# Turning the next chunk's blocks in pairs between the channels of a depthwise convolution

**Trace summary.** One profiled execution on the slowest core, in us unless ns is written; L12 is line 12 of the kernel. 1 busy time (PEld: TensorE's weight loads), 2 busy tenths in 40 slices (PEclk: granted clock), 3 DMA queues, 4 the chain that ended last, 5 costly groups with the idle time before them and its releaser, 6 DMA issues.

```text
span 1661.9 us, 31393 instructions
## 1 busy us (share of the span) xinstructions
PE 1613.5 (97%) x13233; PEld 1125.9 (68%) x13233; DVE 1507.9 (91%) x2006; ACT 958.7 (58%) x1151; POOL 182.3 (11%) x186
## 2 busy tenths in 40 slices
PE   4999999999998999999999999999999999999997
PEld 4999899999984555555555555555555555555554
DVE  7888788899999999999999999999999999999984
ACT  3677677777775555555455455455455455555543
POOL 2433333335330000000000000000000000000000
PEclk9999999999999999999999999999999999999999
DMA  9899999999884554554554454455454455454443
GB/s 242 281 313 317 268 270 291 282 300 297 225 250 150 191 213 166 186 186 157 176 211 182 175 197 158 169 204 196 162 206 162 156 202 210 157 195 177 157 148 124
DMA packets 130448, 345.06 MB, mean 208 GB/s; under 512 B 22762, under 2 KB 89218, under 8 KB 130306
## 3 DMA queue, kind: packets, MB, share of 16 engines
q1 hardware_dynamic: 130306, 343.04, 62.2%
HBM read 239.97 MB, written 103.04 MB: 206 GB/s over the span
## 4 chain that ended last, share of the span: by engine, by line
PE 89%; DVE 5%; DMA 2%; issue 2%; ACT 2%; POOL 0%; DVEq 0%; POOLq 0%
PE banks L1283 67%; PE banks L574 13%; PE banks L552 9%; DMA depthwise_out<-high 2%; DVE high L825 1%; ACT high L664 1%; DVE low L976 0%; PE banks L534 0%; PE banks L529 0%; DVE bn L780 0%; ACT high L673 0%; DVE high L1482 0%; ACT high L1347 0%; DVE high L1441 0%; DVE high L1518 0%
## 5 line engine op out<-in xcount | busy, mean ns | idle before, releaser
L1283 PE MATMUL banks<-high,low 128*128 128x392 f16 x6912 | 1149.4, 328 | 8.1 <-DVE high L1482 5.1
L1283 PEld LDWEIGHTS banks<-high,low 128*128 128x128 f16 x6912 | 669.1, 97 | 488.1 <-issue 6.1
L1347 ACT ACTIVATE high<-high,bias,scale 128x784 f32<-128x784 f32 (+2 forms) x132 | 138.0, 1094 | 390.4 <-DVE high L1528 384.1
L574 PE MATMUL banks<-high 120*128 120x168 f16 (+3 forms) x4608 | 305.4, 219 | 6.1 <-issue 3.1
L574 PEld LDWEIGHTS banks<-high 120*128 120x128 f16 (+1 forms) x4608 | 299.3, 97 | 10.1 <-issue 3.6
L825 DVE TENSOR_TENSOR high<-banks,high 120x1024 f16<-120x1024 f32 x192 | 234.1, 1220 | 32.2 <-ACT high L664 31.5
L664 ACT CAST high<-banks 120x1024 f16<-120x1024 f32 x192 | 194.1, 1011 | 99.2 <-PE banks L552 99.0
L552 PE MATMUL banks<-turn,mid 128*120 128x128 f32 (+1 forms) x1536 | 208.3, 279 | 9.9 <-DVE high L825 6.2
L1307 ACT CAST high<-high 128x1680 f16<-128x1680 f32 x124 | 154.0, 1242 | 96.6 <-DVE high L1469 81.6
L1482 DVE TENSOR_TENSOR high<-high 128x1680 f16<-128x1680 f32 x124 | 181.5, 1463 | 0.0
L552 PEld LDWEIGHTS banks<-turn,mid 128*120 128x120 f32 (+1 forms) x1536 | 164.8, 136 | 12.2 <-DVE high L825 7.7
(11 more groups left out here) (124 smaller groups left out, 834.8 us busy)
## 6 DMA issues: line engine op xcount, KB each, us to landing
low<-in_x_chunks SPq DMA_DIRECT2D x64, 784.0 KB, 15.9
depthwise_out<-high SPq DMA_DIRECT2D x32, 1568.0 KB, 14.5
high<-depthwise_out SPq DMA_DIRECT2D x64, 784.0 KB, 7.2
high<-in_x SPq DMA_DIRECT2D x64, 784.0 KB, 8.8
out<-high SPq DMA_DIRECT2D x63, 784.0 KB, 3.9
high<-band_vectors SPq DMA_DIRECT2D x64, 450.0 KB, 9.0
low<-in_x SPq DMA_DIRECT2D x16, 1624.0 KB, 7.8
mid<-in_x SPq DMA_DIRECT2D x16, 1624.0 KB, 7.8
```

The source lines that it names most:

```text
L574: last = nc.tensor.matmul(dst, D[s][0:size, zd, c, v, :], band[:, r0:r0 + y1 - y0, 0:SW], start=(v == 0 and j == 0), stop=(v == BLOCKS - 1 ...
L1283: last = nc.tensor.matmul(acc, wt[k][:, zw, ci, dx, c * P:(c + 1) * P], U[h][:, zx, ci, PLACE[k], :, 2 * dx:2 * dx + W], start=(n == 0), s ...
L1347: done = nc.scalar.activation(dst, src, ACT.Silu, bias=bias1[:, c:c + 1], scale=scale1[:, c:c + 1])
```

**Starting point.**

- median of three runs: 1659.78 us
- profiled execution: 1663.75 us, span 1661.9 us
- TensorE busy: 1613.5 us (97%)
- VectorE busy: 1507.9 us (91%)
- ScalarE busy: 958.7 us (58%)
- granted TensorE clock, mean: 0.995
- turned blocks (L552): 1536 transposes, 208.3 us
- depthwise matmuls (L574): 4608, 305.4 us
- low halves (L825): 192, 1220 ns each
- high halves (L664): 192, 1011 ns each

**Computes.**

```python
# x: (16, 256, 56, 56) fp32
h = group_norm(x, groups=32)
rep = silu(bn1(conv3x3(h, w3)) + bn2(conv1x1(h, w1)))
y = rep + depthwise7x7(h, dw7) + depthwise7x7(h, dwk)
out = x + silu(bn3(y))
```

**Patch.** TensorE turns blocks 0 and 1 of the next chunk behind channel 0, blocks 2 and 3 behind channel 2, and blocks 4 and 5 behind channel 4. Before, block c was turned behind channel c, for c from 0 to 5. The orders of work on ScalarE and VectorE are left as they are, and so are all waits.

```diff
             for c in range(CC):
                 convolve(n, s, c)
 
-                if has(n, CHUNKS - 2) and c < BLOCKS:
-                    for i in range(CELLS):
-                        turn(n + 1, 1 - s, c, i)
+                if has(n, CHUNKS - 2) and c < BLOCKS and c % 2 == 0:
+                    for v in (c, c + 1):
+                        for i in range(CELLS):
+                            turn(n + 1, 1 - s, v, i)
```

**Predicted.** The prediction took TensorE to bound the depthwise stage: 8 us of new waits plus at most 7 us in chunks already waiting, 13 us taken of these 15, giving 1673 us, slower by 0.8%, range 1662 to 1684 us.

**Effect.** Run time went up by 0.7%.

The changed kernel takes 1671.32 us (median of 8 runs, 1669.6 to 1673.77), the kernel before, beside it, 1658.76 us (1656.55 to 1666.26): slower, with a ratio of 1.007 (95% interval 1.0053 to 1.0087), 12.6 us. The profiled executions differ by 10.1 us (spans 1672.0 and 1661.9); the one of the kernel before, 1663.75 us, lies 5.0 us above its median, the one of the kernel after, 1673.77 us, 2.4 us above. The forecast was 1673 us.

What follows compares the result with a forecast made beforehand.

Steps and rivals of the forecast that it cites:

- Savings near zero: TensorE, depthwise stage: three instead of six entries into turns per chunk, no instruction removed, so next to nothing to save.
- A wait of about 0.3 us in each chunk: TensorE reaches block 3 at 274.67, before VectorE ends subtracting block 1 at 274.97; 23 chunks x 0.35 = 8 us lost.
- Seven more microseconds in the eight chunks that waited already: Where turns already wait 6.2 us for VectorE, TensorE arrives 0.91 us earlier for nothing: 8 x 0.9 = 7 us at most.
- The 2 us for overlap with gaps in instruction issue: Of the 15 us of waits only 13 us were taken, as some overlap gaps in instruction issue.

**Why the prediction was right in its total and its cause, and wrong in three of its terms.**

The prediction said: TensorE is the bound, the change removes nothing, joined turns save next to nothing, and the loss is block 3 waiting for VectorE's subtraction of block 1. It gave 1673 us, 1662 to 1684: 8 us for a wait in 23 chunks, 7 us more in chunks that waited already, less 2 us for overlap. Measured were 1671.3 us against 1658.8 us before (ratio 1.007, 1.0053 to 1.0087).

**The main cause is that with blocks in pairs TensorE reaches block 3 before VectorE has subtracted block 1 from the same buffer, because a statistics piece stands between the subtractions of blocks 0 and 1.** What shows it: with the blocks still in pairs and only that piece moved behind the second subtraction, the kernel took 1660.9 us beside 1661.6 us of the kernel before, so the loss was gone; the chunks with weight work went from 14.91 to 14.38 us, 0.53 us, which is how long a piece holds VectorE (332.00 to 332.53). Ordinary chunks went from 14.44 to 14.17 us. The same move with single blocks gained nothing and took 1665.3 us beside 1658.5 us.

**Savings near zero: right.** Two blocks in a run take 1.78 us, two single ones 1.82 us. This is some 0.1 us a chunk, which the prediction left out and which lies inside the 0.3 us seen.

**A wait of about 0.3 us in each chunk: right for the ordinary chunks, wrong in size for the others.** In the former the chunk went from 14.13 to 14.44 us. In one of them, at 289 us, block 3 came 0.35 us late. The prediction took 0.35 us for all 23 chunks, from a chunk in which VectorE has no weight work before block 0. It read there that VectorE comes late to block 0; but the row has VectorE idle for 0.30 us, waiting for ScalarE's copy. Late it is in the ten chunks behind weight work: there it comes to block 0 about 0.5 us after the copy is made (330.87 after 330.34), and the chunk went from 14.18 to 14.91 us, 0.73 us. This term of the sum, 8 us, measured 7.7 us in the eleven chunks between 298 and 456 us alone, and about 11 us in all chunks up to 456 us but the three named next.

**Seven more microseconds in the eight chunks that waited already: wrong.** TensorE was to come 0.91 us too early there. But of the eight waits (6.2 us) two stand in the first 28 us, where the change moves no block, and three, 2.8 us together, went away: three chunks between 165 and 211 us shrank from 16.37, 16.13 and 15.45 us to 14.44, 14.57 and 14.57 us, 4.4 us gained. In these chunks ScalarE had waited 7.4 us for the store of the depthwise results (8.9 us in the whole stage), and its copy, VectorE's subtraction and TensorE's turn came late one after the other; after, ScalarE did not wait for the store at all. So these three waits were the end of a chain that a DMA began, and the prediction read them as VectorE's own. The other three, near 44, 390 and 462 us, have no such wait before them and had successors in the kernel after (1.08 us at 42 us, 0.71 us at 393 us, 0.61 us at 468 us).

**Left out: the last stretch.** In the last chunks of the stage VectorE has weight transforms of up to 1.67 us between the subtractions, and the stretch to the dense stage went from 40.97 to 44.73 us, 3.8 us. The turns there wait 3.9 us for VectorE in four places, where they waited 0.6 us in one.

So the forecast total came out in part by luck, by misses that cancel: a missing 3.8 us and, in ten chunks, 0.4 us too little on one side, 7 us that did not come and 4.4 us given back on the other. The 2 us for overlap with gaps in instruction issue were not isolated. These amounts are those of one execution each: the traced one of the kernel before lay 5.0 us above its median, so the 4.4 us may be smaller in others, and two executions with the same order of work up to 236 us were 1.9 us apart there. With pairs in the first 16 chunks only, the kernel took 1664.3 us beside 1661.6 us (interval of the difference about -1.7 to 6.5 us): by the medians the first half makes less of the loss than the second.

That the store's waits vanish because the chunks are 0.3 us longer, and leave the transfers more time, is argued only. The traces agree as far as they go: the four kernels whose ordinary chunks take 14.35 to 14.74 us in the late stage were without such a wait, the one with blocks in pairs and the piece moved, with chunks of 14.17 us, had one of 2.0 us, and with pairs in the first half 2.1 us were seen, in the second half. Each is one execution, and no run took the store or its traffic away.

**What to carry to other kernels.**

Before work on the bounding engine is joined into longer runs, lay out for the engine that frees its buffers what stands between the two frees that the run needs: one 0.6 us side job there cost 0.3 us in an ordinary chunk and 0.5 us where that engine was late already, and moving it behind the second free gave it back, with no other change. Count also how far apart two uses of one buffer come in every place of the new order; where pairs and single blocks are mixed it fell from 2.97 to 1.94 us, and the kernel lost as much as with all pairs. Size such a wait in each phase of the stage, not in one chunk, because side jobs of the freeing engine differ from phase to phase.

**What was unexpected in the hardware's behaviour.**

The idle time that a TensorE row shows is less than the delay: for block 3 of a late chunk 0.57 us in the bracket, 0.77 us between the starts beyond what a block takes in a run. With all chunks 0.3 us longer, three chunks of over 15.4 us came down to 14.4 to 14.6 us, while the share of time that the DMA engines were busy was 0.98 to 1.00 in both kernels, in each stretch of 100 us between 100 and 300 us. The Trainium skill's "PSUM — Partial Sum Buffer" page (section "Engine vs sequencer instructions") has it that the queues of VectorE and ScalarE are strict first-in-first-out; the trace agrees, since in the kernel after VectorE took the 0.62 us piece at 332.00, as the program orders it, before the subtraction of block 1, whose copy had been made by 331.73.
